# Applying the Householder reflectors of an eigenvector matrix: the squarings of four blocks side by side instead of one block after the other

**Trace summary.** The page is one execution under the profiler, slowest core; times in us unless marked ns, Lnnn a source line. Parts: engine busy times, 40 slices in busy tenths (PEclk is TensorE's granted clock), DMA queues, the critical chain, the costliest instruction groups (busy, mean ns, idle before and its releaser), DMA issues. The chain is left out here.

```text
span 4024.9 us, 77150 instructions
## 1 busy us (share of the span) xinstructions
PE 2813.9 (70%) x20935; PEld 2105.9 (52%) x20935; DVE 3134.9 (78%) x18070; ACT 866.2 (22%) x3721; POOL 1212.3 (30%) x5211
## 2 busy tenths in 40 slices
PE   5787787777776666665554688879794547668794
PEld 4666666656554554544444554545452326546662
DVE  7888888888888888888886888899899459933464
ACT  1222222222223333333330011101110013221201
POOL 3545545555555555555551111000000000000000
PEclk6555555555555555555555588989897768889868
DMA  1000000000000000000002000000000000000001
GB/s 62 2 2 2 2 2 2 2 2 2 2 2 1 2 2 2 1 1 1 1 1 89 1 1 1 1 1 1 0 1 0 0 0 0 0 0 0 0 0 42
DMA packets 23017, 23.80 MB, mean 6 GB/s; under 512 B 3024, under 2 KB 21328, under 8 KB 22096
## 3 DMA queue, kind: packets, MB, share of 16 engines
q1 hardware_dynamic: 22608, 19.17, 1.5%
HBM read 14.97 MB, written 4.19 MB: 5 GB/s over the span
## 5 line engine op out<-in xcount | busy, mean ns | idle before, releaser
L334 PE MATMUL h_sums<-h_P,ones 128*128 128x60 f32 (+3 forms) x1020 | 315.3, 404 | 244.6 <-DVE h_P L520 166.0
L342 PE MATMUL h_axp<-h_XV,ident 128*128 128x64 f32 x1018 | 337.5, 435 | 183.5 <-POOL h_XV L386 183.5
L804 PE MATMUL d_acc<-d_h,U 128*128 128x512 f32 x1024 | 464.0, 596 | 0.0
L315 PE MATMUL h_sums<-h_parts,ones 128*128 128x19 f32 (+2 forms) x1020 | 315.5, 400 | 189.1 <-DVE h_parts L473 166.4
L334 PEld LDWEIGHTS h_sums<-h_P,ones 128*128 128x128 f32 x1020 | 254.9, 310 | 305.2 <-issue 305.2
L315 PEld LDWEIGHTS h_sums<-h_parts,ones 128*128 128x128 f32 x1020 | 256.7, 312 | 274.9 <-DVE h_parts L473 235.0
L323 PE MATMUL h_axp<-h_XV,x 128*128 128x4 bf16 x11514 | 388.4, 169 | 15.6 <-DVE h_CX L484 15.2
L342 PEld LDWEIGHTS h_axp<-h_XV,ident 128*128 128x128 f32 x1018 | 254.7, 311 | 266.4 <-DVE h_y L558 217.3
L372 POOL TENSOR_TENSOR h_root<-urow,h_halves 128x1 f32<-128x1 f32 x510 | 277.0, 543 | 383.6 <-DVE urow L525 383.6
L323 PEld LDWEIGHTS h_axp<-h_XV,x 128*128 128x128 bf16 x11514 | 362.3, 105 | 32.7 <-DVE h_CX L484 23.4
L804 PEld LDWEIGHTS d_acc<-d_h,U 128*128 128x128 f32 x1024 | 185.5, 191 | 196.9 <-issue 196.9
(11 more groups left out here) (561 smaller groups left out, 6951.8 us busy)
## 6 DMA issues: line engine op xcount, KB each, us to landing
cut<-in_c_cut SPq DMA_DIRECT2D x1, 4608.0 KB, 14.2
x<-in_x SPq DMA_DIRECT2D x16, 256.0 KB, 4.3
out<-x SPq DMA_DIRECT2D x16, 256.0 KB, 3.6
adj<-in_adj SPq DMA_DIRECT2D x1, 1024.0 KB, 5.1
below<-in_c_below SPq DMA_DIRECT2D x1, 1024.0 KB, 7.2
neps<-in_c_neps SPq DMA_DIRECT2D x1, 1024.0 KB, 8.5
UT<-in_c_ramp SPq DMA_DIRECT2D x1, 1024.0 KB, 10.3
same<-in_c_same SPq DMA_DIRECT2D x1, 448.0 KB, 9.8
```

What stands on the lines that cost most here:

```text
L315: nc.tensor.matmul(PS1[:, lo:hi], m.ones[:], parts[:, lo:hi], start=True, stop=True).then_inc(sums_ready, 1)
L334: nc.tensor.matmul(PS2[:, :, T1 * c0:], m.ones[:], P2[:, :, c0:, :].rearrange("p i c t -> p i (c t)"), start=True, stop=True).then_inc(pv_ ...
L342: nc.tensor.matmul(sides(PSE), m.ident[:, r:r + 1].broadcast_to([P, P]), sides(XV[:, cr, 0:2 * RIGHT]), start=True, stop=True).then_inc(ro ...
L804: i = nc.tensor.matmul(acc, m.mixT[:, c, r * P:(r + 1) * P], src[:, :, c, :], start=False, stop=(c == C - 1), skip_group_check=True)
```

**Old kernel.**

- median of 3 runs: 4026.35 us (4025.4 to 4035.18)
- the profiled execution: its time: 4026.71 us
- its span, from the first to the last instruction: 4024.9 us
- PE busy: 2813.9 us (70%)
- DVE busy: 3134.9 us (78%)
- ACT busy: 866.2 us (22%)
- POOL busy: 1212.3 us (30%)
- the stage `apply_reflectors`, 3155.65 to 3269.62 us: 113.97 us

**Task.**

```python
deg = jnp.sum(A, axis=0) + jnp.sum(A, axis=1) - jnp.diagonal(A)
d_inv_sqrt = jnp.where(deg > 0, jax.lax.rsqrt(deg), 0.0)
L_norm = d_inv_sqrt[:, None] * (jnp.diag(deg) - A) * d_inv_sqrt[None, :]
_, U = jnp.linalg.eigh(L_norm)
agg = jnp.einsum('mn,bnd->bmd', U.T, features)
h = jax.nn.relu(agg @ W1 + b1)
out = h @ W2 + b2
return jnp.einsum('nm,bmd->bnd', U, out)
```

**Patch.** Each block gets a PSUM bank `pw[b]` of its own and its own M, MT (both in `MM[b]`), PT and V^T in SBUF. All four Gram matrices, then all four transposes, then the squaring steps round by round (step i of blocks 3, 2, 1, 0, then step i + 1), stand ahead of the products with U. DVE copies M and MT in one instruction of 256 columns. In the part with U, y and z go through `pw[b]`; each V z chunk raises its semaphore by itself, and y of the next block starts with the chunk that the last update leaves alone, each further chunk waiting for its own subtraction. ACT takes over the copies to U, the copies of V^T and two of the four copies to UT; the transposes raise their semaphore after each row of four. DVE's `do` (a wait for its own instruction) stays behind the second of three first steps only.

```diff
-        M, MT, PT = sb("M", P), sb("MT", P), sb("PT", P)
-        vT, y, z = sb("vT", N), sb("y", N), sb("z", N)
+        MM, PT = sb("MM", C, 2, P), sb("PT", C, P)
+        vT, y, z = sb("vT", C, N), sb("y", N), sb("z", N)
         ps = ctx.enter_context(nc.psum_tensor("b_ps", [P, C, N], F32))
-        pw = ctx.enter_context(nc.psum_tensor("b_pw", [P, 3, N], F32))
+        pw = ctx.enter_context(nc.psum_tensor("b_pw", [P, C, N], F32))
...
+            pe.wait_ge(scaled, 1)
+            for b in blocks:
                 for c in range(b, C):
+                    t = nc.tensor.matmul(pw[:, b, 0:P], V(b, c), V(b, c), start=(c == b), stop=(c == C - 1))
+                t.then_inc(power_ready, 1)
+            pe.wait_ge(copied, C)
+            for b in blocks:
                 for c in range(b, C):
+                    t = nc.tensor.transpose(ps[:, b, c * P:(c + 1) * P], V(b, c), m.ident[:])
+                t.then_inc(turned, 1)
+            for i in range(SQUARINGS):
+                for k, b in enumerate(blocks):
+                    pe.wait_ge(power_taken, i * C + k + 1)
+                    M, MT = MM[:, b, 0, :], MM[:, b, 1, :]
+                    if i:
+                        nc.tensor.matmul(pw[:, b, 0:P], M, PT[:, b, :], start=True, stop=True)
+                    nc.tensor.matmul(pw[:, b, P:2 * P], MT, M, start=True, stop=True)
+                    nc.tensor.matmul(pw[:, b, 2 * P:3 * P], M, MT, start=True, stop=True).then_inc(power_ready, 1)
+            for k, b in enumerate(blocks):
+                pe.wait_ge(power_taken, SQUARINGS * C + k + 1)
+                nc.tensor.matmul(pw[:, b, 0:P], MM[:, b, 0, :], PT[:, b, :], start=True, stop=True).then_inc(power_ready, 1)
+            pe.wait_ge(copied, 2 * C)
+            for k, b in enumerate(blocks):
+                pe.wait_ge(power_taken, (SQUARINGS + 1) * C + k + 1)
                 for c in range(b, C):
+                    if c > b:
+                        pe.wait_ge(update_taken, updates(k - 1) + c - b)
+                    t = nc.tensor.matmul(pw[:, b, :], V(b, c), m.U[:, c, :], start=(c == b), stop=(c == C - 1))
+                t.then_inc(yz_ready, 1)
+                pe.wait_ge(yz_taken, 2 * k + 1)
+                nc.tensor.matmul(pw[:, b, :], PT[:, b, :], y[:], start=True, stop=True).then_inc(yz_ready, 1)
+                pe.wait_ge(yz_taken, 2 * k + 2)
                 for c in range(b, C):
+                    nc.tensor.matmul(ps[:, c, :], vT[:, b, c * P:(c + 1) * P], z[:], start=True,
+                                     stop=True).then_inc(update_ready, 1)
...
         def _(act):
             nc.scalar.activation(m.tau[:], m.tau[:], ACT.Sqrt).then_inc(root_done, 1)
+            for r in range(C):
+                act.wait_ge(turned, r + 1)
+                nc.scalar.activation(m.U[:, r, :], ps[:, r, :], ACT.Copy).then_inc(copied, 1)
+            for k, b in enumerate(blocks):
+                act.wait_ge(turned, C + k + 1)
+                nc.scalar.activation(vT[:, b, b * P:N], ps[:, b, b * P:N], ACT.Copy).then_inc(copied, 1)
+            for r in range(1, C, 2):
+                act.wait_ge(turned, 2 * C + r + 1)
+                nc.scalar.activation(m.UT[:, r, :], ps[:, r, :], ACT.Copy).then_inc(copied, 1)
...
+            for i in range(SQUARINGS):
+                for k, b in enumerate(blocks):
+                    dve.wait_ge(power_ready, (i + 1) * C + k + 1)
                     if i:
-                        v.tensor_tensor(PT[:], PT[:], pw[:, 0, 0:P], ALU.add)
-                    v.tensor_copy(M[:], pw[:, 1, 0:P])
-                    v.tensor_copy(MT[:], pw[:, 2, 0:P]).then_inc(power_taken, 1)
-                    dve.wait_ge(power_taken, n * (SQUARINGS + 1) + i + 2)
...
+                        v.tensor_tensor(PT[:, b, :], PT[:, b, :], pw[:, b, 0:P], ALU.add)
+                    v.tensor_copy(MM[:, b], pw[:, b, P:3 * P].rearrange("p (a n) -> p a n", a=2)).then_inc(power_taken, 1)
```

More of the change, by code:

```diff
@@ L1233, in apply_reflectors @@
     with ExitStack() as ctx:
[L1234 to L1238, removed]
+        (step, root_done, scaled, turned, copied, power_ready, power_taken, yz_ready, yz_taken, update_ready,
+         update_taken) = sems(
+            nc, ctx, "b_step b_root_done b_scaled b_turned b_copied b_power_ready b_power_taken b_yz_ready b_yz_taken "
+                     "b_update_ready b_update_taken")
         sb = lambda n, *s: ctx.enter_context(nc.sbuf_tensor("b_" + n, [P, *s], F32))
-        M, MT, PT = sb("M", P), sb("MT", P), sb("PT", P)
-        vT, y, z = sb("vT", N), sb("y", N), sb("z", N)
+        MM, PT = sb("MM", C, 2, P), sb("PT", C, P)
+        vT, y, z = sb("vT", C, N), sb("y", N), sb("z", N)
         ps = ctx.enter_context(nc.psum_tensor("b_ps", [P, C, N], F32))
-        pw = ctx.enter_context(nc.psum_tensor("b_pw", [P, 3, N], F32))
+        pw = ctx.enter_context(nc.psum_tensor("b_pw", [P, C, N], F32))
         block = ctx.enter_context(nc.Block())
         blocks = list(range(C))[::-1]
+        updates = lambda k: sum(C - b for b in blocks[:k])
         @block.tensor
@@ L1251, in _ @@
                     t = nc.tensor.transpose(ps[:, r, c * P:(c + 1) * P], m.vecT[:, c, r * P:(r + 1) * P], m.ident[:])
[L1252 to L1255, removed]
+                t.then_inc(turned, 1)
+            V = lambda b, c: m.refl[:, c, b * P:(b + 1) * P]
+            pe.wait_ge(scaled, 1)
+            for b in blocks:
                 for c in range(b, C):
-                    t = nc.tensor.matmul(pw[:, 0, 0:P], V(c), V(c), start=(c == b), stop=(c == C - 1))
-                t.then_inc(gram_ready, 1)
+                    t = nc.tensor.matmul(pw[:, b, 0:P], V(b, c), V(b, c), start=(c == b), stop=(c == C - 1))
+                t.then_inc(power_ready, 1)
@@ L1259, in _ @@
+            pe.wait_ge(copied, C)
+            for b in blocks:
                 for c in range(b, C):
-                    t = nc.tensor.transpose(ps[:, 0, c * P:(c + 1) * P], V(c), m.ident[:])
-                t.then_inc(vT_ready, 1)
-                for c in range(b, C):
[L1263 to L1275, removed]
+                    t = nc.tensor.transpose(ps[:, b, c * P:(c + 1) * P], V(b, c), m.ident[:])
+                t.then_inc(turned, 1)
@@ L1276, in _ @@
                 for c in range(b, C):
-                    t = nc.tensor.matmul(ps[:, c, :], vT[:, c * P:(c + 1) * P], z[:], start=True, stop=True)
-                t.then_inc(update_ready, 1)
-                pe.wait_ge(update_taken, n + 1)
+                    nc.tensor.matmul(ps[:, c, :], vT[:, b, c * P:(c + 1) * P], z[:], start=True,
+                                     stop=True).then_inc(update_ready, 1)
+            pe.wait_ge(update_taken, updates(C))
             for r in range(C):
@@ L1282, in _ @@
                     t = nc.tensor.transpose(ps[:, r, c * P:(c + 1) * P], m.U[:, c, r * P:(r + 1) * P], m.ident[:])
-            t.then_inc(back_ready, 1)
+                t.then_inc(turned, 1)
         @block.scalar
@@ L1287, in _ @@
             nc.scalar.activation(m.tau[:], m.tau[:], ACT.Sqrt).then_inc(root_done, 1)
+            for r in range(C):
[7 more added lines that the diff above has]
+                nc.scalar.activation(m.UT[:, r, :], ps[:, r, :], ACT.Copy).then_inc(copied, 1)
+            act.wait_ge(copied, 3 * C)
         @block.vector
@@ L1294, in _ @@
             for c in range(C):
[L1295 to L1310, removed]
-                    if i:
-                        v.tensor_tensor(PT[:], PT[:], pw[:, 0, 0:P], ALU.add)
-                    v.tensor_copy(M[:], pw[:, 1, 0:P])
-                    v.tensor_copy(MT[:], pw[:, 2, 0:P]).then_inc(power_taken, 1)
-                    dve.wait_ge(power_taken, n * (SQUARINGS + 1) + i + 2)
[L1316 to L1328, removed]
+                t = v.tensor_tensor(m.refl[:, c, :], m.refl[:, c, :], m.tau[:], ALU.mult)
+            t.then_inc(scaled, 1)
+            for k, b in enumerate(blocks):
+                dve.wait_ge(power_ready, k + 1)
+                v.scalar_tensor_tensor(MM[:, b, 0, :], pw[:, b, 0:P], -1.0, m.upper[:], ALU.mult, ALU.mult)
+                do(v.scalar_tensor_tensor(MM[:, b, 1, :], pw[:, b, 0:P], -1.0, m.lower[:], ALU.mult, ALU.mult))
+                v.tensor_tensor(PT[:, b, :], MM[:, b, 1, :], m.ident[:], ALU.add).then_inc(power_taken, 1)
@@ new lines, in _ @@
+            for i in range(SQUARINGS):
+                for k, b in enumerate(blocks):
+                    dve.wait_ge(power_ready, (i + 1) * C + k + 1)
+                    if i:
+                        v.tensor_tensor(PT[:, b, :], PT[:, b, :], pw[:, b, 0:P], ALU.add)
+                    v.tensor_copy(MM[:, b], pw[:, b, P:3 * P].rearrange("p (a n) -> p a n", a=2)).then_inc(power_taken, 1)
+            for k, b in enumerate(blocks):
+                dve.wait_ge(power_ready, (SQUARINGS + 1) * C + k + 1)
+                v.tensor_tensor(PT[:, b, :], PT[:, b, :], pw[:, b, 0:P], ALU.add).then_inc(power_taken, 1)
@@ new lines, in _ @@
```

(12 more changed lines are left out.)

**Forecast.** Bound: a serial PE-DVE chain with no engine full. Opening 3.2, squarings 19.9, U part 30.3 and end 3.25 give 56.7 us for 113.97; less 3.4 for low clock, 53.9 saved: 3972.4 us, range 3965 to 3991.

**After the run.** Faster: a run takes 1.4% less time than it did.

The changed kernel takes 3970.03 us (median, 3969.2 to 3971.17) against 4026.97 us of the kernel before, measured beside it: a ratio of 0.9855 with a 95% interval of 0.9843 to 0.9866. The profiled execution has a span of 3969.4 us against 4024.9, 55.5 us less.

The account below looks back on a forecast made before the run.

Parts of the forecast that it names:

- The likeliest case: Whole kernel: the forecast of 3972.4 us, counted together with the copy-bound rival, 3966 to 3980 us, chance 0.68.
- The opening: Stage start: Gram matrices wait for the reflectors' scaling alone, 3.2 us in place of 5.6; ACT's copies to U hidden.
- The squarings: First Gram product to y: Gram products, transposes, first round, five full rounds at 2.7 us, last products; 19.9 us.
- the tie with DVE: Full squaring rounds: PE and DVE each need 2.64 us for four blocks, DVE 0.66 us a block.
- The part with U: Products with U: ten pairs of lone product and DVE instruction at 1.91 us, thirteen streamed products at 0.86; 30.3 us.
- The end: Final transposes and copies to UT, shared by DVE and ACT: 2.7 us, 3.25 with the gap to the next stage.
- Low stretches: Within the stage: two stretches of low PE clock at 1.7 us each, 3.4 us added.
- The rule on DVE: Squaring rounds: next DVE instruction waits for an empty pipe; 0.71 us a block, 2.84 a round, 0.7 more in five.
- blocks that do not overlap: Squarings: each block's step waits for another's, paying 1.73 us per block and round; 21 us more, 3993.5 us; chance 0.08.
- the low clock through the part with U: Products with U: clock low throughout, 20.5 us less the 3.4 already taken, 3989.5 us; chance 0.14 with partial cases.
- the copy as the bound: Squarings: merged copy takes 0.56 us, a round 3.2, 2.5 us more, 3975 us; counted within the forecast's 0.68.
- the attention stage: Stage behind: shifted rhythm keeps its batches at low clock, up to 101 us, about 4074 us; 0.03 with similar losses.

Follow-up runs that it names:

- two copies: Changed kernel with M and MT copied by two DVE instructions of 128 columns instead of one merged copy; 3968.36 us, ratio 0.9855.
- ten squarings: Changed kernel with SQUARINGS = 10 in place of six; 3978.50 us, ratio 0.9880.
- y waits for all: Changed kernel in which y of the next block waits for all subtractions of the block before; 3972.25 us, ratio 0.9862.
- idle products alone: Kernel before, with unread identity products added on PE behind squaring steps, last product, z and update, where it waits for DVE; 4009.45 us, ratio 0.9952.

**Why the prediction was right, step by step.**

The forecast was 3972.4 us, the measured time 3970.03. The likeliest case came, and the difference has one main term. Part of the closeness is chance. The forecast for the stage was 60.05 us, low stretches included, and it took 56.31, 3.7 less, just below the 57 to 61 us named as the sign. In the time 2.4 us of this are left, since the stage happened to start 2.15 us later than before, and the median lies 1.14 us below the profiled execution (3971.17) where 0.36 was taken.

- **The opening:** priced 3.2 us to the first Gram product, measured 3.21. ACT's four copies to U took 2.07 us in a row, not 2.4, and were hidden as said.
- **The squarings:** priced 19.9 us from the first Gram product to y, measured 19.82 (3161.01 to 3180.83). A round is 2.68 us, priced 2.64 to 2.7. That it is PE's pace, and not the tie with DVE that I named, is shown by the two copies, which changed nothing. The tie was mis-sized on DVE's side: I counted the merged copy with its length, 0.42 us, but in a row such copies start 0.33 us apart (four in 1.41 us), so DVE needs about 0.53 us a block, an estimate from that spacing and the 0.20 of the addition, where I had 0.66. PE needs 0.67.
- **The part with U:** priced 30.3 us at full clock, measured 30.17.
- **The end:** priced 3.25 us, measured 3.11.
- **Low stretches:** priced 3.4 us, measured none: the clock was at 1.00 throughout the stage of this profile. This is the term that was off. Of the seven kernels that go round by round, three (ten squarings, two copies, y waits for all) show a low stretch in their stage, the first two in its opening, and four none, with nearly the same work. That this profile shows none is therefore partly luck. Without this term the forecast would have been 3969.0.
- **The rule on DVE** (the Trainium skill, "VectorE: DVE Perf Modes", section "The DRAIN you can't avoid"), taken without its exception, would have put a round at 2.84 us; the round of 2.68 with the addition and the copy 0.20 us apart, and the three instructions in 0.67 us, decide for the rows.

Of the rivals, the one of blocks that do not overlap is refuted by the rounds, the low clock through the part with U by its window (PEclk 1.00), the copy as the bound by the two copies, and the attention stage by the time behind the stage, which is the same within the few us by which it varies.

What the prediction did not do is to say where the gain came from. The experiments do: of the 57.7 us, 25.4 are the chains side by side at full clock (81.68 to 56.31), 17.2 are the clock (113.97 to 96.77 with idle products alone), and 15.1 are the rest (96.77 to 81.68). Of this rest, some 2.5 us are still the clock, an estimate: in the kernel before with idle products it was low over the transposes at the end, which cost 1.35 us, and in the opening, which cost about as much. By the experiments on the changed kernel, 2.7 us are the copies on ACT and about 3 the order of y and the subtractions. The serial step is 0.13 us shorter (1.65 against 1.78), which makes 2.6 over 20 steps. The merged copy explains 0.06 of the 0.13: from DVE's addition to PE's next product there are 0.68 us against 0.74. The other 0.07 lie between PE's first product and the addition (0.97 against 1.04); DVE waits there for its own copies as well in the kernel before, but whether that is the cause was not tested. The remaining 4 us or so belong to the Gram matrices, first steps and V^T copies that stood in each block's chain; they were not taken apart one by one. The 25.4 and the 17.2 depend on the order in which they are taken: undoing the rounds alone costs 41.1, because it brings the low clock back.

**What to carry to other kernels.**

In a chain in which two engines take turns, each is idle while the other works, and several such chains one after the other cost the sum of both engines' times for each. If the chains are independent, put them round by round, each with a PSUM bank and buffers of its own; here the pace became that of the busier engine, 0.67 us a step in place of 1.65. The idle time of PE can cost twice, as the clock may go down with it (15.8 of the 41.1 us here): idle products in its waits are a cheap test of how much of a stage is the clock. Look at the new bound afterwards: here the merged copy brought nothing once PE was full, and the next gain lay in taking a link out of the part that was still serial.

**What the runs showed of the hardware that was not expected.**

- The granted clock fell to 0.50 in a stretch in which PE never waited for as long as a microsecond. In the squarings of the kernel with the blocks in series the profile has PE idle for at most 0.72 us at a time, in steps of 1.65 us of which 0.67 are products; the clock was at 1.00 for the first 12 us of them, then fell and stayed down for 51 us. With the same steps and two idle products in each it stayed at 1.00 for the whole stage. It also stayed at 1.00 through the links of the part with U (0.86 of 1.91 us with products) in all but one of the kernels that go round by round.
- DVE instructions on 128 columns of PSUM that last 0.28 us start 0.20 us apart, and four copies of 256 columns, 0.42 us each, went through in 1.41 us, 0.33 apart.
- The same code ahead of the stage took from 3153.1 to 3157.8 us in the profiled executions, and the same code behind it from 753.3 to 758.0 us, so a change of a few microseconds is told by its stage and not by the span.
